# Order and parts of the first loads, and when the first half of x is normalised, in a four-layer kernel

### What does this kernel compute?

```python
def _layernorm(x, axis=-1, eps=1e-05):
    m = jnp.mean(x, axis=axis, keepdims=True)
    v = jnp.var(x, axis=axis, keepdims=True)
    return (x - m) / jnp.sqrt(v + eps)

# layer 1: H, HKV, DH = 16, 4, 128; _rope(x) = x * cos + rotated(x) * sin
q = _rope(einsum('bsd,ed->bse', x, wq)); k = _rope(einsum('bsd,ed->bse', x, wk)); v = einsum('bsd,ed->bse', x, wv)
o = _lightning_attn(q, k, v)          # decayed linear attention, in chunks
x = x + einsum('bse,de->bsd', o, wo)

x = x + ffn(layernorm(x))             # the 64 rows of highest router weight
x = x + causal_attention(layernorm(x))
x = x + ffn(layernorm(x))
```

### Which lines change?

x is loaded with rows of 2 KB (two neighbouring rows of x go to one partition; the host lays x out so that the tiles hold the same rows as before). The first keys' and queries' weights come in two parts (128 KB and 512 KB), cos and sin in two halves each (256 KB), with a semaphore for each part. The order of issue is x0, x1, identity, weights, first halves of cos and sin, x2, x3, raw_v, second halves, raw_wo, tables. VectorE takes the second half's moments behind the first half's normalising and the splitting of its weights. The splitting of raw_v moves back by some slots on ScalarE and VectorE. `WARM_START` goes from 72 to 84.

```diff
-WARM_START = 72
+WARM_START = 84
@@ SyncE
-                sp.dma_start(x_sb[:, 2 * i:2 * i + 2, 0:D], io["x"][rows, :].rearrange("(t p) d -> p t d", p=P))\
+                sp.dma_start(x_sb[:, 2 * i:2 * i + 2, 0:D], io["x"][rows, :].rearrange("(p t) d -> p t d", p=P))\
                   .then_inc(x_loaded[i], 16)
+
+            def load_rope(f):
+                cols = slice(f * HALF, (f + 1) * HALF)
+                for dst, name in ((cos, "cos"), (sin, "sin")):
+                    sp.dma_start(dst[:, cols], io[name][:, cols]).then_inc(rope_in[f], 16)
+
+            def load_first_kq():
+                for i, (first, last) in enumerate(((0, KQ_COLS[0][1]), (KQ_COLS[1][0], KQ_COLS[-1][1]))):
+                    sp.dma_start(raw_kq[:, first:last], io["wkq"][0][:, first:last]).then_inc(first_kq_in[i], 16)
...
             load_x(0)
             load_x(1)
             sp.dma_start(ident[:, :], io["identity"]).then_inc(ident_in, 16)
+            load_first_kq()
+            load_rope(0)
             load_x(2)
             load_x(3)
+            sp.dma_start(raw_v[:, :, :], io["wv"]).then_inc(v_in, 16)
+            load_rope(1)
             load_weights(0)
-            for dst, name in ((cos, "cos"), (sin, "sin")):
-                sp.dma_start(dst[:, :], io[name]).then_inc(rope_in, 16)
@@ VectorE
             moments_of(0)
-            moments_of(1)
             layernorm(0)
             low_weights(0, [0])
             low_input(0)
             low_weights(0, [1, 2])
+            moments_of(1)
             layernorm(1)
-            dve.wait_ge(rope_in, ROPE_TABLES * 16)
             for u, i in IN_FRONT:
-                if (u, i) == (0, 2):
+                if i == 0:
+                    dve.wait_ge(rope_in[u], ROPE_TABLES * 16)
+                if (u, i) == (0, 4):
                     low_values_weights(0)
@@ ScalarE
-                        act.wait_ge(kq_in, (g + 1) * 16)
+                    if n < KQ_PARTS and g == 0:
+                        act.wait_ge(first_kq_in[n > 0], 16)
+                    elif n < KQ_PARTS:
+                        act.wait_ge(kq_in, g * 16)
...
             high_weights(0, [1, 2])
-            high_values_weights(0)
             for u, i in IN_FRONT:
+                if (u, i) == (0, 3):
+                    high_values_weights(0)
@@ GpSimd
-            pool.wait_ge(rope_in, ROPE_TABLES * 16)
             for u, i in IN_FRONT:
+                if i == 0:
+                    pool.wait_ge(rope_in[u], ROPE_TABLES * 16)
                 sines(u, i)
```

More of the change, by code:

```diff
@@ L404, in layer1 @@
         ident_in = sem("ident_in")
+        first_kq_in = [sem(f"first_kq_in{i}") for i in range(2)]
         kq_in = sem("kq_in")
@@ L409, in layer1 @@
         wo_in = sem("wo_in")
-        rope_in = sem("rope_in")
+        rope_in = [sem(f"rope_in{f}") for f in range(HALVES)]
         tables_in = sem("tables_in")
@@ L473, in load_weights @@
                     sp.wait_ge(low_done, (g - 1) * NPARTS + KQ_PARTS)
[L474 to L477, removed]
+                    sp.dma_start(raw_kq[:, :], io["wkq"][g]).then_inc(kq_in, 16)
                     sp.wait_ge(high_done, g * NPARTS)
@@ L707, in high_weights @@
                     raw, hi, _ = weight_part(g, n)
-                    if n < KQ_PARTS:
-                        act.wait_ge(kq_in, (g + 1) * 16)
+                    if n < KQ_PARTS and g == 0:
+                        act.wait_ge(first_kq_in[n > 0], 16)
+                    elif n < KQ_PARTS:
+                        act.wait_ge(kq_in, g * 16)
                         if g >= 2:
@@ L2029, in halves @@
         return np.concatenate([parts[i] for i in order], axis)
-    arrays = {"x": halves(inputs["L0_attn_a_x"][batch], 1)}
+    arrays = {"x": halves(inputs["L0_attn_a_x"][batch], 1).reshape(T // 2, 2, P, D).transpose(0, 2, 1, 3).reshape(S, D)}
     arrays |= layer1_inputs(*(halves(inputs["L0_attn_a_" + n], axis) for n, axis in (("wq", 1), ("wk", 1), ("wv", 1), ("wo", 0))))
```

### What did one profiled run look like?

One profiled execution on the slowest core, in us unless ns is written; L12 is line 12 of the kernel. 1 busy time (PEld: TensorE's weight loads), 2 busy tenths in 40 slices (PEclk: granted clock), 3 DMA queues, 4 the chain that ended last, 5 costly groups with the idle time before them and its releaser, 6 DMA issues. The chain is left out here.

```text
span 417.3 us, 6544 instructions; the slowest of 8 cores (410.9 to 417.3 us)
## 1 busy us (share of the span) xinstructions
PE 386.8 (93%) x2188; PEld 297.8 (71%) x2188; DVE 277.3 (66%) x661; ACT 219.3 (53%) x483; POOL 197.5 (47%) x201
## 2 busy tenths in 40 slices
PE   6898999999999999999999997998798989999896
PEld 6675777868777778687776786977455767667685
DVE  3696885668866677776578887307846767772831
ACT  1469665467734666554666544112136486780531
POOL 1166575556663455564766737300506557510500
PEclk9599999999999999999999999559879999999899
DMA  7992121000110000000000003600000000000001
GB/s 196 314 262 84 53 63 52 1 2 1 64 52 2 0 0 3 2 0 0 2 1 2 1 2 90 188 0 2 0 1 0 2 2 0 0 2 0 2 0 52
DMA packets 8482, 15.59 MB, mean 37 GB/s; under 512 B 2433, under 2 KB 6018, under 8 KB 8066
## 3 DMA queue, kind: packets, MB, share of 16 engines
q1 hardware_dynamic: 8450, 15.18, 12.5%
HBM read 14.65 MB, written 0.52 MB: 36 GB/s over the span
## 5 line engine op out<-in xcount | busy, mean ns | idle before, releaser
L850 POOL TENSOR_TENSOR swapped<-swapped,sin_sb 128x512 f32<-128x512 f32 x40 | 52.9, 1324 | 44.9 <-ACT swapped L737 36.6
L872 POOL TENSOR_TENSOR v_dec_lo<-v_dec,v_dec_hi 128x512 fp32r<-128x512 f32 x28 | 37.6, 1342 | 38.2 <-ACT v_dec_hi L772 38.2
L915 PE MATMUL proj<-xnT_hi,wkq_hi 128*128 128x512 f32 x74 | 43.5, 588 | 1.7 <-DVE xnT_lo L538 1.4
L862 POOL TENSOR_TENSOR q_dec<-qT,outer_sb 128x512 f32<-128x512 f32 x28 | 39.3, 1404 | 4.0 <-DVE qT L552 4.0
L736 ACT ACTIVATE swapped<-proj 64x512 f32<-64x512 f32 x37 | 22.0, 595 | 29.4 <-PE proj L915 29.3
L1747 POOL TENSOR_TENSOR probs_lo_c<-probs_c,probs_hi_c 128x512 fp32r<-128x512 f32 (+3 forms) x29 | 27.7, 974 | 18.6 <-ACT probs_hi_c L1790 18.3
L592 DVE TENSOR_TENSOR oT_lo<-ps_o,oT_hi 128x512 fp32r<-128x512 f32 x28 | 19.3, 689 | 25.2 <-ACT oT_hi L781 25.2
L761 ACT ACTIVATE v_dec<-v_rows,vdecay_sb 128x128 f32<-128x128 f32 x112 | 35.6, 390 | 0.2
L781 ACT ACTIVATE oT_hi<-ps_o 128x512 fp32r<-128x512 f32 x28 | 16.6, 594 | 35.0 <-PE ps_o L985 35.0
L982 PE MATMUL ps_o<-q_dec,state 128*128 128x128 f32 x224 | 30.2, 278 | 3.7 <-issue 2.9
L967 PE MATMUL ps_s<-qT,kT 128*128 128x512 f32 x64 | 33.2, 600 | 0.1
(11 more groups left out here) (299 smaller groups left out, 1006.2 us busy)
## 6 DMA issues: line engine op xcount, KB each, us to landing
raw_kq<-in_wkq SPq DMA_DIRECT2D x4, 640.0 KB, 6.6
raw_wo<-in_wo SPq DMA_DIRECT2D x4, 512.0 KB, 4.3
w<-in_w SPq DMA_DIRECT2D x2, 1024.0 KB
x_sb<-in_x SPq DMA_DIRECT2D x4, 256.0 KB, 4.6
decay_sb<-in_decay SPq DMA_DIRECT2D x1, 1024.0 KB, 14.1
outer_sb<-in_outer SPq DMA_DIRECT2D x1, 1024.0 KB, 14.1
rope_c<-in_a_rope SPq DMA_DIRECT2D x1, 1024.0 KB, 8.0
sel_in_c<-in_a_sel SPq DMA_DIRECT2D x1, 768.0 KB, 7.4
```

Source lines behind the costliest of these rows:

```text
L850: nc.gpsimd.tensor_tensor(swapped[:, r % NSWAP, :], swapped[:, r % NSWAP, :], sin[:, f * HALF:(f + 1) * HALF], ALU.mult)\
L862: nc.gpsimd.tensor_tensor(q_dec[:, s % 2, :, :], qT[:, f, :, i * P:(i + 1) * P], outer[:, g * GROUP:(g + 1) * GROUP, :], ALU.mult).then_in ...
L872: nc.gpsimd.tensor_tensor(v_dec_lo[:, n % 2, :], v_dec[:, n % 2, :], v_dec_hi[:, n % 2, :].bitcast(F32), ALU.subtract)\
L915: last = nc.tensor.matmul(dst, lhs(k, a), rhs(k, b), start=i == 0, stop=i == len(PRODUCTS) - 1)
```

### What were the times without the change?

| | |
|---|---|
| median of 3 runs | 418.9 us (417.88 to 435.4) |
| span of the profiled execution, slowest core | 417.3 us |
| span of the cores | 410.9 to 417.3 us |
| PE busy | 386.8 us, 93% |
| DVE busy | 277.3 us, 66% |
| ACT busy | 219.3 us, 53% |
| POOL busy | 197.5 us, 47% |

### Faster or slower?

New time over old: 1.0052, so slower.

| | before | changed |
|---|---|---|
| time, median | 419.2 us | 421.7 us |
| ratio to before | | 1.0052, 95% interval 1.0027 to 1.0076 |
| span of the profiled execution, slowest core | 417.3 us | 420.3 us (408.7 to 420.3) |
| mean span of all cores over the runs compared | 413.6 us | 415.0 us |
| PE busy | 386.8 us | 389.1 us, 93% |

The changed kernel is slower by about 2.2 us, 0.5%; the forecast was 415.9 us. The medians of the table are over all six executions of each kernel, while the ratio, the 2.2 us and the times of the experiments leave out those that fell in a slower state of the chip, as two of the six before did (435.4 and 444.2 us).

What follows compares the result with a forecast made beforehand. A chain through several engines bounds the first 33 us. The keys' transposes move from 23.43 to near 20.1 us, a gain of 3.3, of which 3.0 is counted in all: 415.9 us, range 412.8 to 418.5.

Steps and rivals of the forecast that it cites:

- The earlier start: First half of x: normalising could begin near 8.3 us, not 10.53, and the first projection near 11.9, not 14.71.
- VectorE's work behind x's landing: Second half, landing near 14.0 us: statistics 0.75, aggregation 0.6, root's round trip 1.3, normalising 1.38, bringing VectorE to 18.1.
- the last term: Normalising the second half of x on VectorE, taken as 1.38 us, before the keys' product with cos.
- The prediction's own way to a slower kernel: Smaller pieces land slower, x ends after 16.5 us, VectorE reaches the keys later: 420.0 us; no chance of its own given.
- the wrong fall: Clock 0.56 in 10 to 12 us; warm-up matmuls avoid this, saving the first three projections some 2.6 us at half speed.
- the step from the transposes to the end: Of 3.3 us gained at the keys' transposes, 3.0 reach the end; VectorE, busy until 30 us, starts only 2.1 earlier.

### Why was the prediction wrong?

The prediction said 415.9 us, 3 us faster; the kernel took 421.7, 2.2 us slower than before.

*The earlier start: right.* It said that the first half could be normalised near 8.3 us and the first projection start near 11.9. On average over the cores these came at 8.13 and 11.97 us; the first projection had started at 14.21 before.

*The main cause: normalising the second half, taken as 1.38 us, took 4.0.* The prediction summed VectorE's work behind x's landing (near 14.0 us: statistics, aggregation, root, normalising) to 18.1 us for the keys' product with cos. Up to the last term the sum came out: the normalising began at 16.75 us on average, and with 1.38 us it would have ended at 18.1. In part that was luck. Behind x's landing it counted the statistics of two tiles, 0.75 us, and on seven of eight cores those of all four came in one stretch of 1.4 to 1.6. And on four cores these did not wait for x at all but for VectorE's own weight splitting, which ended at 12.6 to 13.7 us. But by moving it behind the first half's weight splitting, and by bringing sin's first half early, the change laid it over GpSimd's products with sin, and the two collide: a VectorE operation is held up for about the length of a GpSimd one. On the slowest core each of three normalisings took 1.35 us in place of 0.41, in step with products of 1.3 us. With GpSimd's products held back until the second half was normalised, the four took 1.38 us on every core. With the moments moved alone, and all loads as before, they took 2.7 us on average, so the move is enough for a collision. One core of the changed kernel met only one product: its four took 2.35 us, and its first scores came 0.6 us earlier than before the change, while the other seven were later. TensorE's idle time between the first projection and the keys' transposes grew from 0.85 to 3.48 us; a part of that is the earlier projection, as with the products held back 2.46 us were left. The prediction's own way to a slower kernel, x's second half landing after 16.5 us, did not come about: the last statistics of it began by 14.9 us on every core. VectorE did reach the keys' product with cos later than before, at 20.69 and not 18.76 us, but by the collision.

The Trainium skill, page "SBUF — State Buffer", section "Who interferes with whom", says that VectorE and GpSimd share a pair of SBUF ports, that a tensor_scalar in a two-port mode needs it, as does a VectorE operation with two SBUF inputs when GpSimd reads SBUF, and that the one that issues second waits for the whole instruction of the first. On the waits the trace agrees: 0.41 us became 1.35 beside products of 1.3, and the keys' addition, two SBUF inputs, went from 0.68 in the changed kernel to 1.67 with the products held back, while the products with cos, which read one input from PSUM, stayed at 0.68. That the normalisings ran in a two-port mode is not shown: alone, they start 0.325 us apart for 256 elements, and the products with cos 0.60 us apart for 512, so they are no faster per element. The kernel before paid at the addition too, 1.25 to 1.30 us on every core, here on core 4:

```profile
22.07 1.30 DVE L552 TENSOR_TENSOR kT<-kT,swapped 128x512 f32<-128x512 f32 x1
```

*The clock: the forecast had the wrong fall.* It said that the warm-up matmuls would close the pause and keep TensorE at full clock through the first three projections. TensorE still waited 1.57 us before the first projection, and on four of the eight cores the clock fell at about 12 us. Worse, the new pause near 18 to 23 us, 1.17 us busy in four on the slowest core, was followed by a fall to half clock on seven of eight cores, in the stretch where TensorE sets the pace. From the keys' transposes to the first scores it took 10.96 us on average and not 9.43. That 1.5 us, with the transposes 0.2 us later, is the whole delay of 1.7 us that the front hands on.

*Which of the two it is.* With GpSimd's products held back until the second half was normalised, and nothing else, the kernel still took 421.7 us: the products met the keys' addition, TensorE still paused 2.4 us and the clock fell on five cores behind the pause. With small matmuls in the pause alone it took 421.4 us, with an interval from 0.9988 to 1.0125 of the time before that decides nothing. There the clock held on six cores, whose first scores started at 32.3 us, and fell on two, where they started at 35.5 and 37.2. With both edits it took 418.7 us, ratio 0.9985 to before, with an interval that ends at 1.0020 where the changed kernel's begins at 1.0027, so the loss is gone. The collision comes first in the chain, and the clock's fall behind its pause is the second part. How much of the 2.2 us each is worth in the measured time is not separated, as neither edit alone lowered it. With x's second half loaded ahead of the weights, the normalising started no earlier (16.86 us) and one execution took 421.5 us. In it four cores met one product and started the first scores at 30.1 to 31.1 us, and four met three and started them at 33.4 to 34.5. So x's later landing is not the cause, and on this comparison three products met in place of one cost 3 us or so at the first scores, the clock's fall behind them included.

*The gain itself would have been smaller.* The prediction let 3.0 of 3.3 us at the keys' transposes reach the end. With GpSimd kept off both the normalising and the keys' addition, the transposes started at 20.0 us, where it had put them. That is 2.5 us ahead of the kernel before on average (22.49), and not 3.3, which had been counted from the one core where they were latest (23.43). The time was 419.3 us, ratio 1.0006, with the first scores where they were before (31.94 and 31.92). The later products met later additions, and TensorE waited 2.47 us on one core for the low part of the values' weights. So the step from the transposes to the end failed too.

*Not settled.* Holding the products back alone brought the first scores to 32.1 us in its profile, 1.5 us earlier than in the changed kernel, and its measured time shows nothing of that. The profiled execution was a short one: its spans are 413.2 us on average, and 415.1 over all of its executions compared, 415.0 for the changed kernel. By spans and granted clocks (twice one minus the clock, times the span) its cores spent 34.7 us at half clock on average over these executions, 33.0 in the changed kernel and 29.4 with both edits. Where in the span the added time at half clock lies, and why, no trace here shows, so a loss behind the first scores is not excluded for that kernel.

### What carries over to other kernels?

Before moving a VectorE operation, look at what GpSimd does in the place that it moves to: here a normalising from SBUF to SBUF, and an addition of two SBUF tiles, lost about 1 us for each GpSimd product that they met, and delaying GpSimd moved the collision to the next such operation. A gain of a stage's first link is worth what the last link shows, so follow the chain to where TensorE becomes continuous (here the first scores), and count a pause in front of that stretch as a pause and as a possible fall of the clock. In a program on eight cores compare such a milestone over all cores, since the slowest core sets the time, and add up a forecast from their average and not from one core's rows.

### What did the runs show of the hardware?

- Two trains of operations on VectorE and GpSimd fell into step: one normalising, 0.41 us alone, for each product of about 1.3 us, while the product kept its length (three took 3.9 us, one alone 1.28 to 1.37). VectorE, with the short operations, paid nearly all of it.
- The same normalisings met one product or three, as the engines happened to arrive: four took 2.35 us on some cores and 4.2 us or more on others of one execution.
- In the execution with x's second half loaded ahead of the weights, the stretch at half clock that begins between 253 and 264 us lasted from 3.4 to 27 us on seven cores running the same program, and on one it was missing. The cores' spans ran from 401.0 to 419.6 us, with mean granted clocks of 0.986 and 0.950 on these two. A core's span is thus a poor measure of a change of 1 us. The start of a fixed matmul tells more (the first scores started at 31.1 to 32.9 us on the eight cores before the change), but it is known only for the one execution that was profiled.
